# Identity products in TensorE's waits, and a reordered state-space prelude, in an eight-core layer stack

## The chip, the cores and the metric

One Trainium2 chip, all 8 of its cores; cores 0 to 3 are on one die, 4 to 7 on the other. Each core runs the same program on its own inputs: one of two sequences of 512 tokens, and one of its four blocks of 128 tokens as the block whose output it stores. The cores don't exchange anything. The metric is the device time of the slowest core, in microseconds.

## The reference, cut to what matters

A stack of four parts on x of shape (2, 512, 256), each followed by a residual sum and a layer norm:

```python
x = _layernorm(x + _L0_attn_ref(x, w_qkv, w_o))        # 16 heads of 16, causal softmax
x = _layernorm(x + _L0_ffn_ref(x, ...))                # 16 heads of 128 with rotary, then 4 experts, top 2, gelu
x = _layernorm(x + _L1_attn_ref(x, ...))               # state-space layer, below
x = _layernorm(x + _L1_ffn_ref(x, Wr, Wg, Wu, Wd))     # 8 experts, top 2, silu

# _L1_attn_ref
xn = x * rsqrt(mean(x * x) + EPS) * norm_w
x_inner, z = split(xn @ in_proj_w.T)                   # 512 channels each
xc = silu(conv(x_inner) + conv_b)                      # causal, 4 taps, per channel
x_ssm = xc @ x_proj_w.T                                # 16 of B, 16 of C, 1 of the step
dt = softplus(x_ssm[..., -1:] * dt_w + dt_b)
h = exp(dt_t * A) * h + (dt_t * u_t) * B_t             # 512 channels x 16 states, along the tokens
y_t = sum(h * C_t) + D_param * u_t
return (y * silu(z)) @ out_proj_w.T + residual
```

## The kernel before, in words

The program is written out by hand for each engine, in five blocks one after the other: A, the first attention; B, the second attention; M, its four experts; C, the state-space layer; D, the last eight experts. Each block (`nc.Block()`) has a function for each engine (SyncE issues all DMAs), and inside it semaphores (`wait_ge`, `then_inc`) order the engines. At the end of a block all engines meet before any goes on. Each engine executes its own instructions strictly in the order in which they are written; that order is what "moved" means below.

*The seams.* At the end of A, B and M the residual sum and the norm stand: VectorE takes statistics of four tiles of 128 tokens (L133, L135), POOL takes the power -0.5 (L155, L160), VectorE applies the norm (L146). At the end of A and B TensorE then transposes the normed tiles to channels x tokens (`transpose_tokens`, L173; 8 transposes against `ident`), ScalarE evacuates one half (L179, L183), VectorE the other (L190 to L196); products in F32R work on a high and a low part, `xh` and `xl`. In C the transposes stand at the block's start, and ScalarE (L1374) and VectorE (L1480) evacuate them.

*B.* TensorE projects queries and keys of head 0 (L640 to L642; six products of 512 columns for each), values (L653), then head 1. VectorE adds the bias and rotates (L851, L855), POOL adds the parts (L906), and the heads follow one another. At the end comes the output projection (L709).

*M.* The router's logits (L1027) go to VectorE and ScalarE (`route_shift`, `route_top`, `route_combine`; two Exp), which end in per-token weights. Meanwhile the experts' first products run (`ups`, L1039), then Gelu (L1091), the split (L1135, L1137) and the second products (`downs`, L1063).

*C.* TensorE: transposes, the input projection of four blocks m of 128 channels (L1270 to L1272, 24 products of 512 columns), the same for z on the last 128 tokens (L1279), then for each block m two products with `xc[m]`: L1287, the step's row, into bank 7, whose last increments `c_step`, and L1291, the rows of B and C, into bank 0, whose last increments `c_bc`. ScalarE makes the first tap (L1379), VectorE the three others (L1498), ScalarE silu (L1384) and silu of z (L1393). VectorE starts on the step (L1512) at `c_step`; ScalarE takes Abs, Exp and Ln for the softplus (L1400, L1404, L1420); VectorE makes `dt` and the reversed sums `reach` (L1531, L1536); POOL makes `du` (L1592).

The scan has 16 states n times 4 blocks, 64 steps q. ScalarE: `decay(q)` (L1452, Exp), `copy_b(n)` (L1427), `spread_diag(n)` (L1435, four small ones). TensorE: `spread_b`, `spread_c` (L1304, L1331: rows of B and C spread over the partitions), `drive(r)` (L1325), and `yacc`, the sum over states by products with the identity (L1356). VectorE: `arrive(q)` (L1546) and `scan(q)` (L1555). POOL: `drive(r)` (L1601) and `times_c(n)` (L1609). Memory for the 64 steps is shared: four PSUM banks that hold C's rows (`cb`, banks 2 to 5) serve as `IN_PSUM` and `TURNED` later, once ScalarE has copied them out to `cs` (L1469, `c_cs`). ScalarE's order at the scan's beginning: `copy_b(0)`, `spread_diag(0)`, then for each m the last block of `reach` (L1460) and, for m of 0 and 1, `copy_u(m)` (L1440), then the decays, with three copies of C after the second and one after the third.

After the scan: VectorE adds D times u and multiplies with silu(z) (L1566, L1570), TensorE projects (L1362), VectorE adds and norms, TensorE transposes (L1367); block D: logits (L1649), `ups` (L1659), `turn` (L1668), `downs` (L1675), with Silu on ScalarE (L1703).

A function of ScalarE needs its table in the engine; where the next function isn't in the loaded one, an ACT_TABLE_LOAD is placed right before it. In C that is before the first silu, the Exp of L1396, the first Ln and the first decay.

## Time and profile before

| | us |
|---|---|
| median of 3 runs | 528.0 |
| lowest, highest | 527.62, 550.13 |
| the profiled execution, whole | 528.74 |
| its span, first to last instruction, slowest core (core 2) | 526.7 |
| spans of the 8 cores | 517.5 to 526.7 |
| TensorE, VectorE, ScalarE, POOL busy in it | 430.5, 349.7, 280.8, 208.8 |

The profile is of one execution, on its slowest core. PE is TensorE's products, PEld its weight loads (beside PE), DVE is VectorE, ACT ScalarE, POOL GpSimd, SP SyncE. Times in views are microseconds from the span's start. The granted clock (PEclk) is a share of the full speed of TensorE: 1.00 is 2.4 GHz, 0.50 is 1.2 GHz. A row of a timeline gives start, length, engine, line of the kernel, operation, tiles, and in brackets the idle time of the engine before it with what ended it; a product's length holds its pipeline's tail, so consecutive ones overlap, and the pitch is read from start to start. An fp32 product counts as two records. A row of stretches gives from:to, its length, then the busy time and count of PE, PEld, DVE, ACT and POOL, the mean granted clock, the share of the DMA engines and GB/s.

### The profile page before, as it was taken

The page shows a single profiled execution, that of the slowest core. Times are in us where ns is not written, and L with a number is a line of the kernel's source. Part 1 is how long each engine was busy: PE and PEld are TensorE (multiplying, and loading weights), DVE is VectorE, ACT ScalarE, POOL GpSimd, SP SyncE. Part 2 cuts the span into 40 slices and gives each one's busy share as a digit, 9 for nine tenths or more (in the row PEclk, how much of TensorE's full clock was granted, in tenths as well). Part 3 has the DMA queues.
Part 4 walks back from the last instruction along what each step waited for, and adds up shares of the span by engine and source line. Part 5 has one row for each costly group of instructions (what it writes and reads, how often), then busy time and mean ns, then how long its engine had stood idle before and what let it go on. Part 6 is the DMA issues. An engine that isn't in the chain of part 4 may idle for free. (4 is left out here: it accounts for less than half of the span.)

```text
span 526.7 us, 7725 instructions; the slowest of 8 cores (517.5 to 526.7 us)
## 1 busy us (share of the span) xinstructions
PE 430.5 (82%) x2536; PEld 317.7 (60%) x2542; DVE 349.7 (66%) x786; ACT 280.8 (53%) x688; POOL 208.8 (40%) x170
## 2 busy tenths in 40 slices
PE   3999998848889889898898999699295587776696
PEld 1555655636667767677676887579172465553354
DVE  0376567457869898898987322586775688886421
ACT  0667668213456656656564430143257899995121
POOL 1000000317677666775664100042300988995000
PEclk9899889968989999999999999679688599999699
DMA  6700000012331021010100000410196000000000
GB/s 180 223 2 1 2 2 1 1 42 80 116 106 40 21 80 42 21 60 21 40 2 1 1 2 0 149 25 2 45 311 242 0 2 1 1 0 1 1 0 11
DMA packets 15884, 24.75 MB, mean 47 GB/s; under 512 B 4415, under 2 KB 8387, under 8 KB 15588
## 3 DMA queue, kind: packets, MB, share of 16 engines
q1 hardware_dynamic: 15844, 24.25, 14.5%
q8 instruction: 21, 0.34, 0.3%
q14 instruction: 19, 0.16, 0.1%
HBM read 24.11 MB, written 0.13 MB: 46 GB/s over the span
## 5 line engine op out<-in xcount | busy, mean ns | idle before, releaser
L805 ACT ACTIVATE b_pr<-psum,b_nmax 128x128 f32<-128x128 f32 (+1 forms) x64 | 33.8, 528 | 55.9 <-DVE b_nmax L872 55.7
L906 POOL TENSOR_TENSOR b_qk<-b_part 128x512 f32<-128x512 f32 x32 | 43.3, 1354 | 40.5 <-DVE b_part L855 40.3
L1325 PEld LDWEIGHTS psum<-c_diag,c_duT 128*128 128x128 f32 x256 | 32.9, 208 | 28.6 <-ACT c_diag L1435 24.9
L872 DVE TENSOR_REDUCE b_nmax<-psum 128x1 f32<-128x128 f32 (+1 forms) x64 | 31.3, 491 | 27.7 <-PE psum L671 26.4
L1325 PE MATMUL psum<-c_diag,c_duT 128*128 128x128 f32 x256 | 36.0, 298 | 16.7 <-ACT c_diag L1435 13.5
L855 DVE SCALAR_TENSOR_TENSOR b_part<-psum,b_bqk,b_rope 64x512 f32<-64x512 f32 x64 | 48.0, 750 | 2.1
L880 DVE TENSOR_SCALAR b_pr<-b_pr,b_rsum 128x128 f32<-128x128 f32 (+1 forms) x64 | 47.7, 746 | 2.3
L914 POOL TENSOR_TENSOR b_qk_l<-b_qk,b_qk_h 128x512 fp32r<-128x512 f32 x32 | 41.1, 1297 | 15.4 <-ACT b_qk_h L790 12.0
L1601 POOL TENSOR_TENSOR c_dbu<-c_du,c_bs 128x512 f32<-128x512 f32 x32 | 40.5, 1287 | 7.0 <-ACT c_bs L1427 6.4
L640 PE MATMUL psum<-xh,b_wqk_h 128*128 128x512 f32 x64 | 29.1, 455 | 15.8 <-DVE b_part L855 11.3
L523 DVE TENSOR_REDUCE a_nmax<-psum 128x2 f32<-128x256 f32 (+3 forms) x32 | 26.3, 822 | 22.3 <-PE psum L350 21.8
L563 POOL TENSOR_TENSOR b_wqk_l<-b_wqk,b_wqk_h 128x512 fp32r<-128x512 f32 x2 | 2.5, 1269 | 96.7 <-ACT b_wqk_h L474 96.7
L463 ACT ACTIVATE a_pr<-psum,a_nmax 128x128 f32<-128x128 f32 (+3 forms) x64 | 33.1, 524 | 5.7 <-DVE a_nmax L523 5.1
L709 PE MATMUL psum<-b_wo,b_attT 128*128 128x256 f32 x128 | 30.7, 390 | 2.2 <-ACT b_attT L783 2.2
L359 PE MATMUL psum<-ident,a_pr 128*128 128x128 f32 x160 | 25.2, 289 | 4.4 <-DVE a_prT L530 4.3
L679 PE MATMUL psum<-ident,b_pr 128*128 128x128 f32 x160 | 28.6, 277 | 0.0
L668 PE MATMUL psum<-b_qk_h 128*128 128x128 f32 (+1 forms) x64 | 25.9, 405 | 2.7 <-POOL b_qk_l L914 2.7
L851 DVE SCALAR_TENSOR_TENSOR b_part<-psum,b_bqk,b_rope 128x512 f32<-128x512 f32 x32 | 23.8, 743 | 5.5 <-PE psum L642 5.2
L709 PEld LDWEIGHTS psum<-b_wo,b_attT 128*128 128x128 f32 x128 | 24.1, 195 | 5.1 <-issue 2.3
L641 PE MATMUL psum<-xh,b_wqk_l 128*128 128x512 f32 x64 | 26.5, 413 | 0.0
L642 PE MATMUL psum<-xl,b_wqk_h 128*128 128x512 f32 x64 | 26.4, 413 | 0.0
L155 POOL TENSOR_TENSOR rstd<-var_eps,power 128x2 f32<-128x2 f32 (+1 forms) x4 | 2.6, 652 | 60.0 <-DVE var_eps L120 60.0
(255 smaller groups left out, 1233.0 us busy)
## 6 DMA issues: line engine op xcount, KB each, us to landing
b_wqk<-in_b_wqk SPq DMA_DIRECT2D x16, 256.0 KB, 2.9
d_up<-in_d_wup SPq DMA_DIRECT2D x8, 512.0 KB, 10.6
b_wv<-in_b_wv SPq DMA_DIRECT2D x8, 256.0 KB, 2.7
b_wo<-in_b_wo SPq DMA_DIRECT2D x1, 2048.0 KB, 8.6
d_dn<-in_d_wdn SPq DMA_DIRECT2D x8, 256.0 KB, 10.3
a_wqkv<-in_a_wqkv SPq DMA_DIRECT2D x4, 384.0 KB, 6.2
b_rope<-in_b_rope SPq DMA_DIRECT2D x1, 1024.0 KB, 7.6
m_up<-in_m_wup SPq DMA_DIRECT2D x4, 256.0 KB, 3.3
```

What stands on the lines that cost most here:

```text
L463: act.activation(pr[s % 6][:, 0:w], sc_of(u, n)[:, 0:w], ACT.Exp, bias=nmax[:, s:s + 1], scale=1.0, accum_out=ssum[:, s:s + 1]).then_inc(s ...
L640: pe.matmul(x[:, :], wh, xh[:, kt, :], start=(kt == 0), stop=False)
L679: ins = pe.transpose(tp[s % 2][:, j * P:(j + 1) * P], pr[s % (LAG + 1)][:, j * P:(j + 1) * P], ident[:, :])
L709: ins = pe.matmul(op[t][:, 0:D], attT[:, h, t * P:(t + 1) * P], wo[:, h, :], start=(h == 0), stop=(h == B_H - 1))
L805: act.activation(pr[s % (LAG + 1)][:, 0:w], sc[s % 2][:, 0:w], ACT.Exp, bias=nmax[:, s:s + 1], scale=1.0, accum_out=ssum[:, s:s + 1]).then ...
L855: ins = v.scalar_tensor_tensor(out=t[lo:lo + half_p, 1, :], in0=xb_of(h, c)[hi:hi + half_p, :], scalar=bqk[lo:lo + half_p, c, 1, h:h + 1], ...
L872: v.tensor_reduce(nmax[:, s:s + 1], sc[s % 2][:, 0:w], AX.X, ALU.max, negate=True).then_inc(sem("b_max"), 1)
L880: v.tensor_scalar(p, p, rsum[:, s - 1:s], None, ALU.mult).then_inc(sem("b_pr"), 1)
L906: pool.tensor_tensor(qk[c][:, :], part[c][:, 0, :], part[c][:, 1, :], ALU.add).then_inc(sem("b_qk"), 1)
L914: pool.tensor_tensor(qk_l[h % 2][c][:, :], qk[c][:, :], qk_h[h % 2][c][:, :].bitcast(F32), ALU.subtract).then_inc(sem("b_qk_lo"), 1)
L1325: ins = pe.matmul(TURNED[r % 3][:, j * P:(j + 1) * P], duT[k][:, j * P:(j + 1) * P], diag[n % 2][:, j, :], start=True, stop=True)
L1601: pool.tensor_tensor(dbu[r % 4][:, :], du[:, m, :], bs[n % 2][:, :], ALU.mult).then_inc(sem("c_dbu"), 1)
```

## The change

- A helper `keep_busy(pe, dst, n)` issues n products of the bf16 identity with the bf16 identity four times side by side (512 columns) into a PSUM bank that nobody reads then.
- It is called at the end of A (6 before the transposes, 15 behind), of B (8 and 12), of M (34), in C (10 behind the transposes, 7 behind the x products, 12 before the spreads, 6 before each of the last two sums of `yacc`, 10 before and 11 behind the output projection, 4 behind the last transposes).
- The x products go in another order of blocks.
- ScalarE gets two one-column activations of an unused result: Silu before the first tap, Exp behind the last Ln. A column of ones for them is set by POOL.
- ScalarE's beginning of the scan is written out in another order, with the four copies of C in the order of blocks 2, 0, 3, 1 between decays; the waits on `c_cs` follow.

```diff
+        def keep_busy(pe, dst, n):
+            for _ in range(n):
+                pe.matmul(dst[:, :], ident_bf[:, :], ident_bf[:, :].unsqueeze(1).to_broadcast([P, NT, P]),
+                          start=True, stop=True)
...
                     pe.wait_ge(sem("a_pre"), NT)
+                    keep_busy(pe, bank[5], 6)
                     transpose_tokens(pe, nrm, sem("a_nrm"), sem("a_turn2"))
+                    keep_busy(pe, bank[5], 15)
...
-                        act.wait_ge(sem("a_zeroed"), 2)
+                        act.wait_ge(sem("a_zeroed"), 3)
...
+                    pool.memset(one[:, :], 1.0).then_inc(sem("a_zeroed"), 1)
                     pool.memset(power[:, :, :], -0.5).then_inc(sem("a_zeroed"), 1)
...
                     out_project(NT - 1, range(4, B_H)).then_inc(sem("b_oproj"), 1)
+                    keep_busy(pe, bank[4], 8)
                     pe.wait_ge(sem("b_h"), NT)
                     transpose_tokens(pe, nrm, sem("b_nrm"), sem("b_turn2"))
+                    keep_busy(pe, bank[4], 12)
...
                     downs(MOE_B - 1)
+                    keep_busy(pe, bank[2], 34)
...
                     transpose_tokens(pe, nrm, sem("c_nrm"), sem("c_turn"), sem("m_kept"))
+                    keep_busy(pe, bank[3], 10)
...
-                    for m in range(KI):
+                    def step_row(m):
                         pe.wait_ge(sem("c_xc"), m + 1)
                         ins = pe.matmul(bank[7][:, :], wx[:, m, 2 * NS:ROWS].to_broadcast([P, P]), xc[:, m, :],
                                         start=(m == 0), stop=(m == KI - 1))
...
+                    def rows_of_bc(m):
+                        ins = pe.matmul(bank[0][0:2 * NS, :], wx[:, m, 0:2 * NS], xc[:, m, :],
+                                        start=(m == 0), stop=(m == KI - 1))
...
+                    step_row(0)
+                    rows_of_bc(0)
+                    step_row(1)
+                    step_row(2)
+                    rows_of_bc(1)
+                    step_row(3)
+                    rows_of_bc(2)
+                    rows_of_bc(3)
+                    keep_busy(pe, bb, 7)
                     pe.wait_ge(sem("c_rows"), 1)
...
                             if k:
-                                pe.wait_ge(sem("c_cs"), KI - 1)
+                                pe.wait_ge(sem("c_cs"), 1)
...
                         elif r == 2:
-                            pe.wait_ge(sem("c_cs"), KI)
+                            pe.wait_ge(sem("c_cs"), 3)
...
+                    keep_busy(pe, bb, 12)
                     pe.wait_ge(sem("c_sel"), 16)
                     pe.wait_ge(sem("c_split"), 1)
                     spread_b(0)
...
+                        if n == NS:
+                            pe.wait_ge(sem("c_bs"), NS)
+                        if n >= NS:
+                            keep_busy(pe, bb, 6)
                         if n >= 2:
                             pe.wait_ge(sem("c_hc"), n - 1)
...
+                    keep_busy(pe, bb, 10)
                     pe.wait_ge(sem("c_y"), 1)
...
                     ins.then_inc(sem("c_oproj"), 1)
+                    keep_busy(pe, bank[3], 11)
                     pe.wait_ge(sem("c_res"), 1)
...
                     ins.then_inc(sem("c_turn2"), 1)
+                    keep_busy(pe, bank[3], 4)
...
                         act.activation(xh[:, k, :], bank[k][:, :], ACT.Copy, scale=rmsw[:, k:k + 1]).then_inc(sem("c_hi"), 1)
+                    act.activation(unused[:, 0:1], one[:, :], ACT.Silu)
...
                         act.activation(LOGS[m][:, :], du[:, m, :], ACT.Ln, bias=1.0).then_inc(sem("c_l"), 1)
+                    act.activation(unused[:, 1:2], one[:, :], ACT.Exp)
...
-                        elif q % 2 and q > 1:
+                        elif q == 3:
                             act.wait_ge(sem("c_cs"), 2)
+                        elif q == 5:
+                            act.wait_ge(sem("c_cs"), 4)
...
+                    def last(m):
                         act.wait_ge(sem("c_dt"), m + 1)
                         act.activation(reach[:, m, LAST], dt[:, m, LAST], ACT.Copy).then_inc(sem("c_reach_last"), 1)
...
+                    copy_b(0)
+                    act.wait_ge(sem("c_nega"), 1)
+                    last(0)
+                    decay(0)
+                    spread_diag(0)
+                    last(1)
+                    copy_u(0, bank[1])
+                    last(2)
+                    decay(1)
+                    copy_u(1, bank[0])
+                    last(3)
+                    copy_c(2)
+                    decay(2)
+                    copy_c(0)
+                    decay(3)
+                    copy_b(1)
+                    copy_c(3)
+                    spread_diag(1)
+                    copy_c(1)
+                    for n in range(1, NS):
+                        decay(KI * n)
+                        if n + 1 < NS:
+                            copy_b(n + 1)
+                        decay(KI * n + 1)
+                        decay(KI * n + 2)
+                        if n + 1 < NS:
+                            spread_diag(n + 1)
+                        decay(KI * n + 3)
```

## Rows read from the trace of the kernel before

**Rows 1.** Span and mean granted clock of the slowest core

```profile
core 2: 526.7 us, clock 0.909
```

**Rows 2.** Stretches, core 2: length, busy us by engine, clock, DMA share, GB/s

```profile
109.00:120.00 11.00, 6.02 (x17) 4.40 (x17) 6.14 (x13) 1.41 (x2) 0.32 (x1) 0.53 0.31 91
331.00:342.00 11.00, 7.68 (x29) 6.56 (x29) 5.44 (x27) 2.02 (x5) 0.00 (x0) 0.53 0.50 169
372.00:387.00 15.00, 6.90 (x22) 5.50 (x22) 8.33 (x24) 3.90 (x8) 1.46 (x3) 0.54 0.41 124
390.00:400.00 10.00, 10.00 (x38) 3.87 (x36) 5.24 (x8) 5.54 (x9) 0.00 (x0) 1.00 1.02 393
403.00:424.00 21.00, 11.65 (x58) 10.16 (x60) 14.61 (x31) 19.18 (x41) 13.68 (x9) 0.51 0.02 7
430.00:480.00 50.00, 37.89 (x233) 27.75 (x236) 42.97 (x150) 50.00 (x111) 45.11 (x37) 1.00 0.00 1
485.00:503.00 18.00, 12.67 (x24) 6.25 (x24) 6.86 (x30) 1.88 (x3) 0.55 (x1) 0.62 0.00 1
```

**Rows 3.** TensorE at both clocks: start, length, instruction; then L1304 alone

```profile
383.46 0.63 PE L1270 MATMUL psum<-xh,c_win_h 128*128 128x512 f32 x1
...
383.89 0.63 PE L1271 MATMUL psum<-xh,c_win_l 128*128 128x512 f32 x1
...
387.46 0.39 PE L1270 MATMUL psum<-xh,c_win_h 128*128 128x512 f32 x1
...
387.69 0.40 PE L1271 MATMUL psum<-xh,c_win_l 128*128 128x512 f32 x1
...
L1304 PE MATMUL psum<-c_bcs,c_sel x10: 379/379/634, 414.7 to 467.7; 128*128 128x512 bf16 x10
```

**Rows 4.** Timeline, attention to attention: TensorE, then VectorE

```profile
108.59 0.67 PE L173 MATMUL psum<-ident,scratch 128*128 128x128 f32 x4 [1.88 <-DVE scratch L146]
...
115.35 0.76 PE L640 MATMUL psum<-xh,b_wqk_h 128*128 128x512 f32 x1 [4.42 <-PEq L273]
...
118.36 0.75 DVE L851 SCALAR_TENSOR_TENSOR b_part<-psum,b_bqk,b_rope 128x512 f32<-128x512 f32 x1 [3.47 <-PE psum L642]
```

**Rows 5.** Timeline, attention to experts: TensorE, then ScalarE

```profile
335.35 3.55 PE L1027 MATMUL psum<-m_wr,scratch 128*128 128x4 f32 x16 [3.07 <-PEq L601]
...
341.81 1.28 ACT L1091 ACT_TABLE_LOAD   x1
```

**Rows 6.** Timeline, experts to state space: TensorE, then VectorE

```profile
378.00 1.94 PE L173 MATMUL psum<-ident,scratch 128*128 128x128 f32 x8 [8.29 <-PEq L1012]
...
382.04 0.77 PE L1270 MATMUL psum<-xh,c_win_h 128*128 128x512 f32 x1 [2.10 <-DVE xl L1480]
...
385.86 8.99 DVE L1498 SCALAR_TENSOR_TENSOR c_xc<-psum,c_cw,c_xc 128x511 f32<-128x511 f32 x12 [2.90 <-ACT c_xc L1379]
```

**Rows 7.** Timeline, state-space prelude: TensorE, VectorE, then ScalarE twice

```profile
392.19 1.07 PE L1287 MATMUL psum<-c_xc,c_wx 128*128 128x512 f32 x2
...
399.47 0.81 DVE L1512 TENSOR_SCALAR c_dt<-psum,c_cols 128x512 f32<-128x512 f32 x1 [4.62 <-PE psum L1287]
...
412.84 0.60 ACT L1440 ACTIVATE c_duT<-psum 128x512 f32<-128x512 f32 x1 [1.08 <-PE psum L1309]
...
421.16 0.73 ACT L1452 ACTIVATE c_decays<-c_reach,c_nega 128x512 f32<-128x512 f32 x1
```

**Rows 8.** Timeline, end of the scan and last stage, TensorE

```profile
484.79 1.82 PE L1356 MATMUL psum<-c_hc,ident 128*128 128x512 f32 x2 [1.79 <-POOL c_hc L1609]
...
488.56 3.63 PE L1362 MATMUL psum<-c_wout,c_gz 128*128 128x256 f32 x8 [1.94 <-DVE c_gz L1570]
...
494.65 0.44 PE L1367 MATMUL psum<-ident,res 128*128 128x128 f32 x2 [2.46 <-DVE res L1580]
...
496.86 8.02 PE L1659 MATMUL psum<-d_up,scratch 128*128 128x512 f32 x12
...
504.94 1.88 PE L1659 MATMUL psum<-d_up,scratch 128*128 128x512 f32 x4
```

More of the change, by code:

```diff
@@ L113, in build_program @@
         wts = sb("wts", [P, NT, 2])
+        one = sb("one", [P, 1])
+        unused = sb("unused", [P, 4])
         def norm_var(v, own, tiles, var, scale=None):
@@ L1453, in decay, with copy_c @@
                                        scale=nega[:, m, n:n + 1]).then_inc(sem("c_da"), 1)
[L1455 to L1458 removed]
+                    def last(m):
                         act.wait_ge(sem("c_dt"), m + 1)
                         act.activation(reach[:, m, LAST], dt[:, m, LAST], ACT.Copy).then_inc(sem("c_reach_last"), 1)
[L1461 to L1470 removed]
+                    def copy_c(i):
+                        act.wait_ge(sem("c_cb"), 4 * i + 4)
+                        act.activation(cs[:, 4 * i * P:4 * (i + 1) * P], cb[i][:, :], ACT.Copy).then_inc(sem("c_cs"), 1)
+                    copy_b(0)
[20 more added lines that the diff above has]
+                        if n + 1 < NS:
                             copy_b(n + 1)
[L1472 removed]
+                        decay(KI * n + 1)
+                        decay(KI * n + 2)
+                        if n + 1 < NS:
                             spread_diag(n + 1)
+                        decay(KI * n + 3)
                 @blk.vector
```

23 lines of the change are left out of this document (4 added, 19 removed).

## The prediction

> **What bounds the kernel now.** I read the clock of each core first, then the busy time in stretches around the places where one stage hands over to the next, then the instructions there in order of time. The slowest core spans 526.7 us at a mean granted clock of 0.909 [rows 1]. The stretches show where the missing share is: 109 to 120, 331 to 342, 372 to 387, 403 to 424 and 485 to 503 us have granted clocks of 0.53, 0.53, 0.54, 0.51 and 0.62, so 1.2 GHz most of the time, while a dense stretch such as 390 to 400 has 1.00, 2.4 GHz [rows 2]. In each, TensorE had been idle for microseconds before. What it pays is in the pitch of the same products: start to start 0.43 us (383.46 to 383.89) at the lower clock and 0.23 us (387.46 to 387.69) at the higher one [rows 3].
>
> The path changes its engine. Between stages all engines meet, and VectorE's norm comes last. After that TensorE's first products release VectorE (it idles 3.47 us for them at 118.36) [rows 4]; in the state-space stage TensorE comes first, then VectorE's convolution, then TensorE's x products, then ScalarE, which is busy 50.00 of 50 us from 430 to 480 [rows 2]; in the last stage it is TensorE alone. So a gain in the steady scan needs ScalarE; a gain at a seam goes through.
>
> **The sum, part by part.** All against the profiled execution: 526.7 us of span, 528.74 us in all, 0.7 us above the median of 528.0.
>
> *Price of what is added.* keep_busy's product streams 512 bf16 columns. Such products take 379 ns at the median and 634 ns at most, tails included; the other 512-column products take 0.39 and 0.63 us at pitches of 0.23 and 0.43 us [rows 3]. The bf16 record is 0.01 us shorter, so I take 0.22 us, and 0.43 at the lower clock. Nobody reads the results: such a product costs only by being still queued on TensorE when the next real one is ready, or by delaying the meeting of the engines.
>
> *Attention to attention (6, then 15).* The transposes end and TensorE idles 4.42 us until 115.35 [rows 4]. 6 x 0.22 = 1.3 us stand in the 1.88 us of idle before the transposes at 108.59, 15 x 0.22 = 3.3 us in the 4.42. Both fit. With the higher clock the last transposes end some 0.4 us earlier, VectorE's evacuation behind them with it. The first projection, 6 products, takes 6 x 0.20 = 1.2 us less, and VectorE, which idled for it, starts its rotation 1.6 to 1.8 us earlier; POOL's additions follow it. I take **1.8 us**. Bounds: -2 (the 15 run at 0.43, 6.4 us, and end 2.0 us after 115.35) to 2.5 (the second head's projection comes early as well).
>
> Here a rule of the Trainium skill can be weighed, though the sum doesn't use it. The row of 109 to 120 shows the clock low from its beginning, with transposes running [rows 2, 4], which agrees with the Trainium skill, "TensorE: Matmul & The Clock Gate", Part 4, by which transposes don't count as activity the way products do. By it the clock could fall in spite of the 6, and the 15 would begin at half clock and raise it while they run; they would overrun by about 0.5 us, and the seam would give 1.3 instead of 1.8 us.
>
> *Attention to experts (8, then 12).* 8 x 0.22 = 1.8 us stand before the transposes, where the norm's chain leaves about as much; 12 x 0.22 = 2.6 us in the 3.07 us before 335.35 [rows 5]. The router's 16 records there take 3.55 us, each set by its weight load at the lower clock; at the higher one half, 1.75 us less. Behind them is a chain: shift, exponential, top two, a second exponential, a table load of 1.28 us at 341.81, the first Gelu [rows 5]; ScalarE and VectorE are then on the path until about 350. With 0.3 us from the transposes I take **2.1 us**. Bounds: -2.1 (12 at 0.43) to 4.3 (a later fall near 348, in which 24 products of 256 columns pay 0.09 us each, goes too; nothing in the edit reaches it, so I leave it out).
>
> *Experts to state space (34, then 10).* The 34 run straight on behind the last expert at the full clock, 34 x 0.22 = 7.5 us in 8.29 us of idle [rows 6]. The 8 transposes take 1.94 us; at the full clock 1.0, so 0.9 less. The 10 take 2.2 us, about the idle of 2.10 us before 382.04. The first projection gives 6 x 0.20 = 1.2 us more, and VectorE's chain of 12 taps, 8.99 us from 385.86, runs 2.1 us earlier [rows 6]. But the x products are held by TensorE: of the 24 products from 382.04 on, the first ten or so ran at 0.43 (2.0 us more than at 0.23), so the x products can start 0.9 + 2.0 = 2.9 us earlier than 392.19 [rows 7].
>
> *x products by blocks.* Nothing waits between them: seven stand between 392.19 and VectorE's start at 399.47 [rows 7], 1.0 us each. The step's last one moves from 7th to 6th place: 1.0 us. VectorE idles 4.62 us for exactly that one. The rows of B and C stay in 8th place, and their first use comes after three VectorE operations of 0.8 us: covered. The fourth block must be there earlier: the taps end at 385.86 + 8.99 - 2.1 = 392.7, its silu at 393.3, and place 6 begins at 394.3. With that cover gone it would cost up to 1 us. To the step: **3.9 us**; bounds 1.0 (the clock not held) to 4.9.
>
> *Tables and C copies.* Silu's table load moves into ScalarE's idle time before the first tap: it was covered before, so 0. Exp's load moves from before the first decay to behind the last logarithm. On ScalarE's queue the copy of B, the diagonals and the copies of u stand behind it, and TensorE's transposes of u wait for that copy of B. Before, ScalarE idled twice in this part for those transposes, 1.08 us at 412.84 being the longer wait [rows 7]. In the new order the first decays stand in those gaps, and one operation of about 0.2 us is added, so the fifth decay, 421.16 [rows 7], comes earlier by less than the two waits. The first drives get duT and diagonals some 1 us later than before, but VectorE waits for decays then, as before. I take **0.8 us**; bounds -1 (the second drive's wait for a C copy becomes the last one) to 1.6. The 7 and 12 products there (1.5 and 2.6 us) lie beside VectorE's split of B and C and the logarithms: 0. ScalarE, full until the scan's end, hands all this on. On the queues of SP and POOL nothing moves but a first memset of one column, long before its use.
>
> *Scan's end and last stage (6, 6, 10, 11, 4).* The last sum, 484.79, two records in 1.82 us, takes 0.9 less; the output projection, 8 records in 3.63 us, 1.7 less; transposes and router 0.5 less; 12 records of ups in 8.02 us, against 1.88 for 4 afterwards (0.43 each), 2.7 less [rows 8]. The ups bound that stage: VectorE has routed before the third is done. From 5.8 us I take 0.2 for the 10, whose 2.2 us stand in 1.94 before 488.56; the 11 (2.4) fit the 2.46 us before 494.65, the 4 (0.9) the meeting: **5.6 us**. Bounds: -4 (6, 10, 11 and 4 at 0.43 overrun by 1.2, 2.3, 2.2 and 0.8 us, less what still gains) to 6.
>
> The sum: 1.8 + 2.1 + 3.9 + 0.8 + 5.6 = 14.2 us, so 514.5 us for such an execution and 513.8 at the median. Of eight counts that fit within 0.1 to 1 us some will overhang, and the fall of the clock is not in step with the program: I give 0.7 us back. **Forecast: 514.5 us**, 0.974 of before.
>
> **The rivals.**
>
> A. *Only what ScalarE and TensorE hand on returns.* In the stages behind the two seams before attention and experts, VectorE and POOL set the pace, and their 3.9 us vanish: 528.0 - (3.9 + 0.8 + 5.6) = 517.7 us. For it: in the scan TensorE is busy 37.89 of 50 us and nothing waits for it [rows 2]; attention could be like that. Against: VectorE idled 3.47 us for TensorE at 118.36 [rows 4], and the chain behind the router has no slack.
>
> B. *The clock falls all the same in each seam*, in the transposes and in the short idle around the meeting, and about half of the 12.4 us that the clock gives (14.2 less 1.0 and 0.8) is lost: 528.0 - 1.8 - 6.2 = 520 us. For it: the fall before 109 came after less than 2 us of idle [rows 4].
>
> C. *Identity products don't hold the clock* (the other side, and that the change doesn't do what it says). Then each runs at 0.43 us once the clock has fallen: 15 overrun by 2.0, 12 by 2.1; of the 34 the last 21 or so, behind a fall near 372 [rows 2], take 9.0 us and end 3.4 us late, the 10 behind them 2.2, the tail's four 6.5. That is 16.2 us, less 1.8 for x products and copies: 542 us. It decides from the point at which more than 7 of the 12 run at half clock (3.07 / 0.43). Against it: dense products of other kinds raised the clock in every such place, and the 34 follow straight on a full stage. For it: no row shows such products alone, and 403 to 424, which has the bf16 spreads in it, stayed at 0.51 [rows 2].
>
> D. *A busier TensorE makes the chip give less clock where TensorE alone sets the pace*: some 50 us, the later experts, the state-space projections and the last stage. Rows bound the loss by nothing (390 to 400: 1.00 [rows 2]) and by twice the time; a quarter more there gives 514.5 + 12 = 526.5 us, not faster by 2%.
> The Trainium skill, "TensorE: Matmul & The Clock Gate", Part 1, speaks for D: once three cores of a die run dense products, the clock goes to 13/16; by that figure the 50 us would grow by 11.5. The trace disagrees so far: all eight cores run this program, and the dense 10 us stand at 1.00.
>
> **Chances.** Forecast 0.63 (by itself 509 to 517), A 0.14, B 0.12, C 0.06, D 0.05. A measurement of this kernel tells about 2% from no change: 517.4 us. Faster by more: 0.62 of the forecast, 0.07 of A, 0.02 of B, 0.71 in all; within 2%: 0.01, 0.07, 0.10 and D's 0.05, 0.23; slower: C, 0.06. The range goes from 508.5, where the later fall near 348 goes too and nothing overhangs, to 521.5, which holds A and B and leaves out C and D.
>
> **What would show it.** The same stretches at or near 1.00, except 403 to 424; mean clocks near 0.95; the first rotation, the first Gelu, the step's first use and the last ups earlier by 1.8, then 3.9, 7.8 and 14 us in all; keep_busy products 0.22 us apart that end before TensorE's next wait does. Wrong if they stand 0.43 apart, if the meetings wait for TensorE, if its gain reappears as idle time of VectorE or ScalarE, or if the fifth decay comes no earlier after the last logarithm than before.

## The result, and the profile after

The median after the change is 513.3 us (512.11 to 514.26, 4 runs), and the ratio to the kernel before is 0.9724, 95% interval 0.9687 to 0.9761. The plain median of before beside these runs, 539.07, holds two disturbed executions (550.13 and 550.33 beside 527.62 and 528.0) and is no base for a ratio. The forecast was 514.5 us and 0.974. The profiled execution took 514.26 us, with a span of 512.3 us on core 6.

The cores first: span, and mean granted clock.

```profile
core 0: 512.2 us, clock 0.963
...
core 2: 508.1 us, clock 0.925
core 3: 508.2 us, clock 0.921
...
core 6: 512.3 us, clock 0.963
core 7: 504.7 us, clock 0.971
```

All clocks have risen from 0.91 or so [rows 1], but cores 2 and 3 stand apart at 0.92; that is new, and has a part of its own below. The same stretches as in [rows 2], core 6 of the kernel after; columns as there:

```profile
107.00:118.00 11.00, 8.70 (x41) 4.94 (x42) 7.19 (x19) 1.41 (x2) 1.11 (x1) 1.00 0.13 47
329.00:340.00 11.00, 10.41 (x49) 7.56 (x49) 7.00 (x34) 4.18 (x7) 0.00 (x0) 0.84 0.57 189
370.00:385.00 15.00, 14.02 (x78) 9.79 (x75) 10.77 (x23) 8.11 (x13) 0.47 (x3) 1.00 0.56 160
...
400.00:417.00 17.00, 10.68 (x61) 9.00 (x62) 13.21 (x31) 16.87 (x39) 15.93 (x11) 0.80 0.02 6
420.00:470.00 50.00, 38.10 (x236) 27.75 (x236) 42.93 (x147) 50.00 (x111) 45.59 (x37) 1.00 0.00 1
475.00:493.00 18.00, 17.14 (x65) 8.77 (x65) 7.96 (x33) 3.47 (x8) 0.86 (x2) 1.00 0.00 1
```

Clocks of 0.53, 0.53, 0.54 and 0.62 have become 1.00, 0.84, 1.00 and 1.00, and the prelude's 0.51 (403 to 424), which the prediction expected to stay, 0.80. The steady scan (420 to 470) is what it was: ScalarE full, 50.00 of 50 us. So the change did what it says, and the question is what each seam handed on. The instructions, core 6, in order of time:

```profile
107.31 1.47 PE L169 MATMUL psum<-ident_bf 128*128 128x512 bf16 x6 [0.52 <-DVE pre L557]
108.61 0.72 PE L181 MATMUL psum<-ident,scratch 128*128 128x128 f32 x4
...
110.49 3.40 PE L169 MATMUL psum<-ident_bf 128*128 128x512 bf16 x15
115.33 0.47 PE L651 MATMUL psum<-xh,b_wqk_h 128*128 128x512 f32 x1 [1.43 <-PEq L281]
117.07 0.75 DVE L864 SCALAR_TENSOR_TENSOR b_part<-psum,b_bqk,b_rope 128x512 f32<-128x512 f32 x1 [2.37 <-PE psum L653]
325.93 1.89 PE L169 MATMUL psum<-ident_bf 128*128 128x512 bf16 x8
329.41 2.75 PE L169 MATMUL psum<-ident_bf 128*128 128x512 bf16 x12
332.75 1.98 PE L1040 MATMUL psum<-m_wr,scratch 128*128 128x4 f32 x16 [0.59 <-PEq L612]
337.64 1.28 ACT L1105 ACT_TABLE_LOAD   x1
365.51 7.51 PE L169 MATMUL psum<-ident_bf 128*128 128x512 bf16 x34
373.96 1.07 PE L181 MATMUL psum<-ident,scratch 128*128 128x128 f32 x8 [0.94 <-PEq L1025]
374.86 2.32 PE L169 MATMUL psum<-ident_bf 128*128 128x512 bf16 x10
377.23 0.47 PE L1285 MATMUL psum<-xh,c_win_h 128*128 128x512 f32 x1
```

Fifteen identity products last 3.40 us, 0.22 each with the last one's tail, and leave TensorE idle for 1.43 us before 115.33; twelve last 2.75 and leave 0.59 before 332.75. In the first seam three numbers show what came of it. The first transposes begin at 108.61 (108.59 before) and the first projection at 115.33 (115.35 before [rows 4]): on these two cores the meeting of the engines ends when it ended. VectorE's rotation, behind six products, begins at 117.07 and not at 118.36 [rows 4]. Over all eight cores the first projection stands 8.9 us behind A's last output product before and 8.8 after: on five cores the transposes ended 0.3 us sooner and the meeting with them, on the other three they had already run at the full clock, and core 6's own meeting took 0.15 us longer than those of the others. So 0.1 us of the gain lies ahead of the meeting and 1.3 us in the products behind it.

The last part, core 6, TensorE; it answers to [rows 8]:

```profile
475.37 1.12 PE L1391 MATMUL psum<-c_hc,ident 128*128 128x512 f32 x2 [0.33 <-POOL c_hc L1669]
...
478.49 1.94 PE L1398 MATMUL psum<-c_wout,c_gz 128*128 128x256 f32 x8
480.27 2.54 PE L169 MATMUL psum<-ident_bf 128*128 128x512 bf16 x11
482.89 0.44 PE L1404 MATMUL psum<-ident,res 128*128 128x128 f32 x2
483.16 1.03 PE L169 MATMUL psum<-ident_bf 128*128 128x512 bf16 x4
...
484.64 0.58 PE L1709 MATMUL psum<-d_wr,scratch 128*128 128x8 f32 x4 [0.45 <-PEq L1264]
485.07 5.40 PE L1719 MATMUL psum<-d_up,scratch 128*128 128x512 f32 x12
```

1.82 us have become 1.12, 3.63 have become 1.94, 8.02 have become 5.40. The 11 products show no idle time before 482.89: they end as the transposes become ready. The last four are too many. Core 2 of the kernel before has, where the last stage's router starts:

```profile
496.02 0.99 PE L1649 MATMUL psum<-d_wr,scratch 128*128 128x8 f32 x4 [0.93 <-PEq L1250]
```

There the router stood 1.37 us behind the last transposes (494.65 [rows 8]) and 0.48 us behind VectorE's copy of them, for which the engines' meeting waited. Now it stands 1.75 us behind them (482.89 to 484.64), 0.85 us behind that copy and 0.45 us behind the end of the four products: the meeting waits for TensorE. All eight cores show it, 1.40 us before and 1.75 after in the mean, so the four cost 0.4 us.

By milestones, each the start of an instruction, mean over the 8 cores of one trace (the changes are taken before rounding):

| from, to | before | after | change | forecast |
|---|---|---|---|---|
| last output product of A, first rotation of B | 11.9 | 10.5 | -1.4 | -1.8 |
| to the last output product of B | 209.1 | 208.9 | -0.3 | 0 |
| to the router | 7.1 | 7.0 | -0.1 | |
| to Gelu's table load | 6.5 | 4.8 | -1.6 | -2.1 (with the line above) |
| to the last expert product | 27.0 | 27.1 | +0.1 | 0 |
| to the first state-space projection | 12.6 | 11.8 | -0.8 | -0.9 |
| to VectorE's first tap | 3.8 | 2.5 | -1.3 | -1.2 |
| to the step's first use | 13.5 | 11.8 | -1.7 | -1.8 |
| last Ln to last decay | 72.5 | 71.0 | -1.5 | -0.8 |
| last decay to the last expert product of D | 41.4 | 36.4 | -5.0 | -5.6 |

The second line is a mean of two kinds of core: the two at the low clock took 211.2 and 211.3 us for it, the other six 208.1 in the mean, 1.1 us less than before.

### The profile page after: what moved, and what is told of

Its sections match the earlier page's. It is cut to its first block and busy times, and to the rows that moved or that the text cites. A ratio compares the mean times of both kernels' runs of the same rounds, so it can differ in the third digit from the quotient of the medians.

```text
span 512.3 us, 8015 instructions; the slowest of 8 cores (504.7 to 512.3 us)
## 1 busy us (share of the span) xinstructions
PE 446.7 (87%) x2683; PEld 321.4 (63%) x2683; DVE 352.4 (69%) x786; ACT 281.2 (55%) x690; POOL 208.5 (41%) x171
## 5 line engine op out<-in xcount | busy, mean ns | idle before, releaser
L893 DVE TENSOR_SCALAR b_pr<-b_pr,b_rsum 128x128 f32<-128x128 f32 (+1 forms) x64 | 50.4, 787 | 2.3
L1355 PEld LDWEIGHTS psum<-c_diag,c_duT 128*128 128x128 f32 x256 | 31.6, 200 | 28.3 <-ACT c_diag L1476 28.2
L1355 PE MATMUL psum<-c_diag,c_duT 128*128 128x128 f32 x256 | 34.6, 290 | 16.4 <-ACT c_diag L1476 15.8
L651 PE MATMUL psum<-xh,b_wqk_h 128*128 128x512 f32 x64 | 28.5, 445 | 13.2 <-DVE b_part L868 11.8
L169 PE MATMUL psum<-ident_bf 128*128 128x512 bf16 x141 | 32.6, 379 | 0.5 <-DVE pre L557 0.5
L367 PE MATMUL psum<-ident,a_pr 128*128 128x128 f32 x160 | 26.3, 299 | 4.6 <-DVE a_prT L540 4.5
## 6 DMA issues: line engine op xcount, KB each, us to landing
b_wo<-in_b_wo SPq DMA_DIRECT2D x1, 2048.0 KB, 10.5
```

The costliest lines, as they stand in the source:

```text
L169: pe.matmul(dst[:, :], ident_bf[:, :], ident_bf[:, :].unsqueeze(1).to_broadcast([P, NT, P]), start=True, stop=True)
L651: pe.matmul(x[:, :], wh, xh[:, kt, :], start=(kt == 0), stop=False)
L893: v.tensor_scalar(p, p, rsum[:, s - 1:s], None, ALU.mult).then_inc(sem("b_pr"), 1)
L1355: ins = pe.matmul(TURNED[r % 3][:, j * P:(j + 1) * P], duT[k][:, j * P:(j + 1) * P], diag[n % 2][:, j, :], start=True, stop=True)
```

## The experiments

What the measured ratios can't split, the milestones can: they repeat to about 0.1 us from kernel to kernel where nothing was edited and no core ran at 0.81, except in the second attention and in the experts, where single falls of the clock come on different cores and the means differ by up to 1 us.

### Without the products, and the products alone

no_keep takes every `keep_busy` out of the changed kernel and leaves the new order of the x products and ScalarE's new order; keep_only puts the helper and its calls alone into the kernel before.

```diff
# no_keep, against the changed kernel
-                    keep_busy(pe, bank[5], 6)
                     transpose_tokens(pe, nrm, sem("a_nrm"), sem("a_turn2"))
-                    keep_busy(pe, bank[5], 15)
...
# keep_only, against the kernel before: the reverse, at all twelve places
+                    keep_busy(pe, bank[5], 6)
                     transpose_tokens(pe, nrm, sem("a_nrm"), sem("a_turn2"))
+                    keep_busy(pe, bank[5], 15)
...
```

> All identity products are taken out of the changed kernel; the new order of the x products, the two early table loads and the new order of ScalarE at the scan's beginning stay. Theory (the identity products hold the clock and carry most of the gain): the granted clocks at the seams are those of before (0.53 or so), and only the other parts remain, 1.0 us for the x products and 0.8 to 1.5 us for ScalarE's order: about 525.5 to 526 us, 0.995 to 0.997 of before. Rival (the reordered state-space prelude carries a good half): 520 us or less, under 0.985.

> The kernel before with the identity products alone, at the same places and in the same numbers; the order of the x products, of the tables and of ScalarE's first decays is the one of before. Theory: 0.978 of before (516.3 us), 2 to 3 us behind the changed kernel; the step's first use comes 2.9 us earlier than before instead of 3.9. Rival (the parts need one another, for instance the 7 and 12 products in the prelude delay TensorE where ScalarE waits in the old order): 0.985 or more.

Measured: no_keep 525.63 us, 0.9932 (0.9900 to 0.9964); keep_only 517.21 us, 0.9763 (0.9693 to 0.9834). In no_keep all seam intervals are those of before; only the step (-1.3) and the decays (-1.5) gain. In keep_only all the others have the values of the changed kernel (-1.4, -1.6, -0.8, -1.3, tail -5.0), the step -0.5 and the decays 0. So the products give 1.4 + 1.6 + 0.8 + 1.3 + 0.5 + 5.0 = 10.6 us and the two orders 2.8, together 13.4; the changed kernel has 13.6. The ratios agree within their intervals: 0.7% and 2.4% against 2.8%. No_keep, core 6, shows the low clocks back; in the first stretch the fall comes later on this core, so that the row has 0.76:

```profile
108.00:122.00 14.00, 7.09 (x28) 5.54 (x29) 9.02 (x21) 1.41 (x2) 1.38 (x2) 0.76 0.28 78
332.00:347.00 15.00, 11.69 (x40) 9.79 (x40) 9.14 (x37) 5.48 (x9) 1.54 (x2) 0.54 0.49 153
373.00:388.00 15.00, 7.36 (x23) 5.95 (x24) 8.33 (x24) 5.82 (x10) 1.46 (x3) 0.54 0.47 133
483.00:501.00 18.00, 12.68 (x25) 6.38 (x25) 6.84 (x30) 1.88 (x3) 0.55 (x1) 0.55 0.00 1
```

### Transposes in place of products

The prediction weighed a rule by which transposes don't hold the clock. keep_turns puts two fp32 transposes of the identity where one product stood.

```diff
         def keep_busy(pe, dst, n):
             for _ in range(n):
-                pe.matmul(dst[:, :], ident_bf[:, :], ident_bf[:, :].unsqueeze(1).to_broadcast([P, NT, P]),
-                          start=True, stop=True)
+                for half_of in range(2):
+                    pe.transpose(dst[:, half_of * P:(half_of + 1) * P], ident[:, :], ident[:, :])
```

> The changed kernel, but each identity product is replaced by two fp32 transposes of the identity, which take TensorE about as long (0.11 us each at the full clock). Theory A (what holds the clock is that TensorE runs anything at all): as the changed kernel, 0.972. Theory B (transposes don't hold the clock as products do, as the Trainium skill, TensorE: Matmul & The Clock Gate, Part 4, has it): granted clocks of about 0.5 at the seams as before, the transposes at 0.21 us each overrun their gaps by some 16 us in all, and the time is 540 us or so, 1.02 or more of before.

Measured: 515.82 us, 0.975 (0.9681 to 0.9819), and every interval as in the changed kernel. Core 6 of keep_turns, one instruction group and three stretches:

```profile
106.97 3.44 PE L170 MATMUL psum<-ident 128*128 128x128 f32 x30
```

```profile
103.00:114.00 11.00, 8.68 (x62) 7.35 (x61) 7.07 (x18) 1.41 (x2) 1.11 (x1) 1.00 0.14 34
366.00:380.00 14.00, 13.10 (x92) 11.69 (x91) 9.91 (x20) 7.02 (x10) 0.35 (x2) 1.00 0.65 184
472.00:490.00 18.00, 17.50 (x87) 11.74 (x86) 7.34 (x30) 3.81 (x9) 0.55 (x1) 1.00 0.01 2
```

Thirty transposes last 3.44 us, as long as the 15 products, and the clock stays at 1.00 through three seams; in the fourth, 325 to 336, it is 0.84, as with the products. So in [rows 4] it wasn't the kind of instruction that had let the clock fall, but the idle time around it. The Trainium skill, "TensorE: Matmul & The Clock Gate", Part 4, says that the full clock doesn't engage for transposes, since they don't count as busy time in the same way; this kernel disagrees, at 1.00 in three seams with transposes as the only filling.

### Too many products

over_m doubles the 12 behind B's transposes, behind which TensorE idled for 0.59 us.

```diff
-                    keep_busy(pe, bank[4], 12)
+                    keep_busy(pe, bank[4], 24)
```

> The changed kernel with 24 instead of 12 identity products behind the transposes ahead of the experts. The 12 end some 0.5 us before the engines meet. Theory: 12 x 0.22 = 2.6 us less 0.5: the router starts 2.1 us later behind the last output projection of the second attention (9.1 instead of 7.0 us), all else shifts by that, 515.5 us. Rival (the products run at 0.43 us because the clock falls in the transposes): 4 us or more.

Measured: 521.43, 521.73 and 523.85 us, 528.3 for the kernel before beside them, so 0.987 to 0.992, without an interval. Core 6:

```profile
325.45 5.34 PE L169 MATMUL psum<-ident_bf 128*128 128x512 bf16 x24
331.24 1.92 PE L1040 MATMUL psum<-m_wr,scratch 128*128 128x4 f32 x16 [0.45 <-PEq L612]
```

The last output product of B to the router takes 9.5 us and not 7.0. Between the train's end (330.79) and the router 0.45 us are left even now, as behind the four products of the last stage, which I take for the meeting itself; of the 0.59 before 332.75 in the changed kernel only 0.14 were free. 12 x 0.22 = 2.64, less 0.14, is the 2.5 measured. That is the price of products that overhang; the expectation had 2.1, with 0.5 us taken for free. Against 0.972 the kernel lost 1.5 to 2%, 8 us or more; in the trace the rest of it stands on two cores at a low clock, told below.

### The x products' order

no_xorder gives the x products their old order in the changed kernel.

```diff
-                    step_row(0)
-                    rows_of_bc(0)
-                    step_row(1)
-                    step_row(2)
-                    rows_of_bc(1)
-                    step_row(3)
-                    rows_of_bc(2)
-                    rows_of_bc(3)
+                    for m in range(KI):
+                        step_row(m)
+                        rows_of_bc(m)
```

> The changed kernel with the x products in the order of before (step and rows of B and C block by block). Theory: the step's last product is 7th again, so VectorE's first use comes 1.0 us later behind the convolution's start (12.8 instead of 11.8 us), and all behind it too. Rival (another product or silu 3 is late instead): less than 0.3 us.

Measured: 514.43 us in a single run, and in its trace (core 4, VectorE) the interval from the first tap to the step:

```profile
378.71 8.99 DVE L1553 SCALAR_TENSOR_TENSOR c_xc<-psum,c_cw,c_xc 128x511 f32<-128x511 f32 x12 [1.62 <-ACT c_xc L1413]
391.67 2.25 DVE L1567 TENSOR_SCALAR c_dt<-psum,c_cols 128x512 f32<-128x512 f32 x3 [3.96 <-PE psum L1303]
```

12.96 us, in the changed kernel 11.78 (379.76 to 391.54 on core 6), before 13.61 (385.86 [rows 6] to 399.47 [rows 7]). Over all cores the order gives 1.2 us (forecast 1.0), and since the whole of "to the step" is 3.8, the clock gave 2.6 (forecast 2.9).

### ScalarE's order and its tables

late_tables drops the two one-column activations, so that the tables load where the first silu and the first decay need them. old_act keeps them and puts ScalarE's old order back.

```diff
# late_tables
-                    act.activation(unused[:, 0:1], one[:, :], ACT.Silu)
-                    act.activation(unused[:, 1:2], one[:, :], ACT.Exp)
# old_act (cut)
-                    last(0)
-                    decay(0)
-                    spread_diag(0)
...
+                    spread_diag(0)
+                    for m in range(KI):
+                        act.wait_ge(sem("c_dt"), m + 1)
+                        act.activation(reach[:, m, LAST], dt[:, m, LAST], ACT.Copy).then_inc(sem("c_reach_last"), 1)
+                        if m < 2:
+                            copy_u(m, bank[1 - m])
...
```

> The changed kernel without the two activations of an unused result, so that Silu's table is loaded right before the first silu and Exp's right before the first decay again; ScalarE's new order stays. Theory (what was gained is idle time filled; ScalarE is then without a gap either way): from the last logarithm to the last decay 71.0 us as in the changed kernel (72.5 before), within 0.2 us, and the step's first use unmoved. Rival (the early loads carry the gain): 72.3 us or more.

> The changed kernel with ScalarE's order and waits at the scan's beginning put back to those of before; both tables are still loaded early. Theory (the early Exp load falls into the time in which ScalarE waited for the transposes of u, so it fills the same idle time): 71.3 us from the last logarithm to the last decay, 0.3 us more than the changed kernel. Rival (the order carries the 1.5 us): 72.3 us or more.

Measured in a single run each: 512.16 and 514.07 us. The last Ln to the last decay: 72.5 us before, 72.0 in old_act, 71.0 in the changed kernel, 70.8 in late_tables. So loading early gives 0.5 with the old order, as a load fills idle time there, and nothing, rather 0.2 lost, with the new one; the order gives 1.0 beside early loads, and 1.7 without them. Old_act keeps two waits (core 3); in the changed kernel (core 6) there is none between 400.49 and 411.75:

```profile
399.97 0.60 ACT L1481 ACTIVATE c_duT<-psum 128x512 f32<-128x512 f32 x1 [0.40 <-PE psum L1339]
...
402.08 0.60 ACT L1468 ACTIVATE c_bs<-psum 128x512 f32<-128x512 f32 x1 [0.51 <-PE psum L1334]
```

```profile
398.31 2.16 ACT L1459 ACTIVATE psum<-c_du 128x512 f32<-128x512 f32 x4
400.49 1.28 ACT L1461 ACT_TABLE_LOAD   x1
401.78 0.20 ACT L1461 ACTIVATE unused<-one 128x1 f32<-128x1 f32 x1
...
411.75 0.71 ACT L1495 ACTIVATE c_decays<-c_reach,c_nega 128x512 f32<-128x512 f32 x1
```

From Ln to the fifth decay it is 13.44 us; before, it was 14.91, with the wait of [rows 7] and its smaller neighbour inside: 1.76 us of idle gone, 0.2 us of one-column activation and its like added.

### Products between the experts

In the experts stage the clock falls in every core of the changed kernel, near 348 on core 6. more_m puts two products before each of four small ones there; the wait that it adds (`m_hid`) is met 3 us earlier.

```diff
+                        pe.wait_ge(sem("m_hid"), 1)
...
+                            keep_busy(pe, up[0], 2)
```

> The changed kernel with two more identity products ahead of each of the four products of the experts' second biases (8 in all, 1.8 us), where TensorE idles 0.7 us and then runs small products, and behind which the clock is at 1.2 GHz for 3.4 to 6.8 us in every core (345 to 352 in core 6). Theory: the fall goes, 24 products of 256 columns take 0.12 instead of 0.21 us, TensorE is the bound from there to the experts' end, and 1.5 to 2.2 us are gained: 0.969 of before. Rival (VectorE's additions and split set the pace there, or the 1.8 us delay them): no change against the changed kernel, 0.972, or 1 us more.

Measured: 515.69 us, 0.9739 (0.9652 to 0.9827). From Gelu's table load to the last expert product it is 29.4 us in the mean and not 27.1. On three of the eight cores the fall is gone, and even they took 27.2 us, against 26.7 on cores of the changed kernel that have a short one; on three others it lasts longer than on any core of the changed kernel, and they took 31.7. Core 1, of these, then core 0, without the fall:

```profile
338.00:357.00 19.00, 18.32 (x68) 12.22 (x68) 12.26 (x22) 6.12 (x11) 6.24 (x4) 0.72 0.15 47
```

```profile
331.00:350.00 19.00, 18.32 (x98) 13.40 (x98) 15.92 (x32) 7.44 (x12) 6.24 (x4) 0.97 0.17 56
```

Both show TensorE busy 18.32 of 19 us, but 68 instructions against 98. So the expected 1.5 to 2.2 us aren't there to be had even where the clock holds. What is queued ahead of real work in a stage that has no room for it costs a little at the high clock, and several microseconds where the clock falls all the same.

### Two cores at 0.81, and the first attention

In the trace after, cores 2 and 3 run the whole second attention at a third level of the clock. Core 2, then core 1:

```profile
115.00:270.00 155.00, 150.56 (x757) 120.38 (x755) 127.12 (x242) 90.24 (x233) 106.09 (x85) 0.81 0.19 51
```

```profile
116.00:270.00 154.00, 139.23 (x792) 110.03 (x791) 136.54 (x249) 91.17 (x237) 107.33 (x85) 0.98 0.17 54
```

The records give 0.93 for 114 to 115 and 0.81 from 115 on until 273. On core 2 the 15 products end at 108.4 and the second attention's first projections start at 109.7, at the full clock, so the low clock comes 6 us behind the train, in dense work of the program itself. It costs the two cores 3.2 us: 211.2 and 211.3 us to the last output product against 207.4 to 208.6 on the other six. One theory blames the 15 products, the other chance. no_a takes the two calls at the end of A out.

```diff
-                    keep_busy(pe, bank[5], 6)
                     transpose_tokens(pe, nrm, sem("a_nrm"), sem("a_turn2"))
-                    keep_busy(pe, bank[5], 15)
```

> The changed kernel without the 6 and 15 identity products at the end of the first attention; all others stay. Theory: the seam's 1.4 us (means over the eight cores) come back, so the first rotation is again 12.0 us behind the first attention's last output projection instead of 10.5, and nothing else moves: 514.7 us. Beside it a question: in the profiled execution of the changed kernel two cores of a die ran the second attention (114 to 273 us) at a granted clock of 0.81, which costs them 3.2 us there. Theory P: the products at this seam, which all cores run at nearly the same time right before, bring that on, and without them no core has it. Rival: it comes with any kernel in which TensorE works more, and is still there in about half of the executions.

Measured: 515.52 us, 0.9776 (0.9755 to 0.9798). No core at 0.81 in five executions; but the rotation is as late as before (12.0 us), the second attention takes 209.6 us where the changed kernel's six cores at the full clock took 208.1, and the time is no better. So the low clock goes with the products at A's end. On a core that keeps its clock they are worth 3.0 us, 1.5 in the seam and 1.5 behind it; on a core at 0.81 the 3.2 us take that back.

A second loss sits in the first attention: the clock falls there on some cores near 20, 34, 55 or 75 us, each fall makes its end about 2 us later, and the three cores with three or four falls (0, 4 and 6) are the slowest of the trace. heads adds two products behind the scores in A (16 in all); heads_no_a does so without the 21 at A's end; heads_7 with 7 in place of the 15.

```diff
# heads, heads_no_a and heads_7: behind the scores of a head, in A
+                        if u < PAIRS_A and at < 2:
+                            keep_busy(pe, xb, 2)
...
# heads_no_a besides
-                    keep_busy(pe, bank[5], 6)
-                    keep_busy(pe, bank[5], 15)
# heads_7 besides
-                    keep_busy(pe, bank[5], 15)
+                    keep_busy(pe, bank[5], 7)
```

> The changed kernel with two more identity products behind the first and the second scores of each of the four head groups of the first attention (16 in all, into the bank of the projections, which is free there), where TensorE waits 0.4 to 0.8 us. In the changed kernel the end of the first attention comes at 100.7 to 106.5 us over the cores, and the late cores are those with two to four falls of the clock in it (around 20, 35, 55 and 75 us), which the change doesn't touch. Theory (the slowest core is slow by these falls, and products in the short waits hold the clock there too): all cores end the first attention at 100 to 102 us, no fall in it, and the slowest core gains 4 us: 509 us, 0.964 of before. Rival (the 0.4 us delay the transposes, or the falls come all the same): 513 us or more.

> The last kernel without the 6 and 15 products at the end of the first attention. Theory: as in the run without them, no core has the granted clock of 0.81 in the second attention, and the first rotation comes 1.5 us later: 510.5 us, 1 to 1.5 us behind the last kernel, unless cores at 0.81 are then its slowest, in which case the two are equal. Rival (what brings the 0.81 on is that all cores run the same dense products close together, which the more even first attention makes likelier): 0.81 in this kernel as well.

> The kernel with products in the group heads of the first attention, and at that attention's end 6 and 7 instead of 6 and 15. Theory (what brings on 0.81 in pairs of cores is the length of the train of products that all cores run together before the second attention starts dense): with half of it no core or few have 0.81, the clock still holds, the rotation comes 10.5 to 11 us behind the last output projection, and the kernel beats both: 511 us, 0.967 of before. Rival 1 (any train there does it): 0.81 in about half of the executions, as with 15. Rival 2 (7 are too few to hold the clock): as without them, 12.0 us, 512.5 us.

Measured: heads 515.21 us, 0.9738 (0.9709 to 0.9768); heads_no_a 512.49, 0.9705 (0.9685 to 0.9725); heads_7 511.75, 0.9681 (0.9669 to 0.9694). The first attention ends at 101.4 to 103.2 us on the cores of heads (100.7 to 106.5 in the changed kernel) and at 101.0 to 102.6 on those of heads_7. Core 1 in A, first the changed kernel, then heads_7:

```profile
54.00:59.00 5.00, 5.00 (x78) 3.76 (x78) 2.50 (x6) 3.11 (x12) 0.00 (x0) 0.82 0.00 0
75.00:79.00 4.00, 4.00 (x59) 2.97 (x55) 2.21 (x5) 2.18 (x11) 0.00 (x0) 0.83 0.00 2
```

```profile
54.00:59.00 5.00, 5.00 (x84) 3.72 (x76) 2.66 (x7) 3.57 (x15) 0.00 (x0) 1.00 0.00 0
75.00:79.00 4.00, 4.00 (x59) 2.97 (x58) 2.14 (x6) 2.93 (x11) 0.00 (x0) 1.00 0.02 4
```

In all three the falls in the first attention are gone, as expected, but not the time that was expected of it: 509 us for heads, 510.5 for heads_no_a. Heads has cores at 0.81 in all six executions and gives back what it won: its profiled execution has cores 0 and 1 at a mean clock of 0.874 and spans of 518.8 and 519.0 us, while its cores 2 to 5 take 505.3 to 507.0; this execution and one like it (521.05 and 521.37 us) aren't in the ratio. With 7 products no core went to 0.81 in the five executions of the ratio, and the seam keeps part of its gain (11.4 us to the rotation, between 12.0 and 10.5): they don't hold the clock throughout, on core 1 it is 0.51 from 111 to 114. heads_7 is the fastest kernel of the study, by ratio 0.4% ahead of the changed one; the two were measured in different sets of executions, and their intervals just touch (0.9694 and 0.9687). On one chip, side by side, heads_no_a is ahead of heads by 0.3%, the other way than expected. In heads_7's set no kernel with 15 products ran, so that 7 avoid the low clock where 15 bring it on is likely, and not shown side by side.

## Why the prediction came out as it did

The forecast was 514.5 us and the median is 513.3; the ratios are 0.974 and 0.972, the range holds it, and "faster by over 2%" came true. The mechanism was right: the products hold the clock, and TensorE's waits at the seams pass on what it gives. The forecast's sum was 14.2 us less 0.7; the milestones give 13.6. But the total agrees better than its terms, and three steps failed: what ScalarE's new order gives (0.8 us, measured 1.5), what the transposes ahead of the meetings give (0.4 and 0.3 us, measured 0.1 and 0.1), and that the last four products fit into their meeting (they cost 0.4 us).

- *Attention to attention, 1.8: 1.4 in the seam.* The step that failed is "the last transposes end some 0.4 us earlier, VectorE's evacuation behind them with it". It was read from core 2, where they did, by 0.3; on three of the eight cores the transposes had run at the full clock before too, and in the mean the meeting ended 0.1 us sooner. The 1.2 us of the projection came. Not in the sum, and only in its bound, are the 1.1 us by which the second attention itself got shorter on the six cores that kept their clock.
- *Attention to experts, 2.1: 1.7.* The same step failed: of the 0.3 from the transposes 0.1 came (7.1 us to the router before, 7.0 after), since they had run at the full clock on half of the cores. The router's products went from 3.55 to 1.98 us, 1.6 for the 1.75 forecast, and the chain behind them had no slack, as argued.
- *To the step, 3.9: 3.8, with errors inside that cancel.* 2.6 from the clock (forecast 2.9) and 1.2 from the order (forecast 1.0, one pair of products).
- *ScalarE, 0.8: 1.5, the largest miss in proportion.* "Comes earlier by less than the two waits" took half of their 1.76 us where nearly all of it was gone. It is the order that gains; the early load costs 0.2 beside it.
- *Scan's end and last stage, 5.6: 5.0.* The last sum gave 0.7 (1.82 to 1.12 us) and not 0.9; the output projection (1.7) and the ups (2.6) came as worked out. The router gave 0.4 of the 0.5 for transposes and router, and "the 4 (0.9) the meeting" failed: they end after VectorE's copy, the meeting waits for them, and the 0.4 is gone. The prediction had named this as a sign of being wrong ("if the meetings wait for TensorE").
- *The 0.7 for overhang*: 0.4 of it is that last meeting; the other groups overhang by no more than 0.1 us in the rows above. Not foreseen was the 3.2 us of two cores at 0.81; it hardly reaches the result here, since those cores (508.1 and 508.2 us) weren't the slowest. The slowest core gained 14.4 us of span (526.7 to 512.3) and the mean of the milestones 13.6, as the slowest core is another one.

So the total held partly by luck: 0.4, 0.4 and 0.6 us too much in three terms stand against 0.7 too little in ScalarE's and the 0.7 held back, and in the mean over the cores the 1.1 us that six of them won in the second attention are taken back in good part by the two at 0.81.

Of the rivals, A falls (behind the first two seams the stages take no longer than before, -0.3 and +0.1 us, so the 1.4 and 1.6 us are handed on); B falls (the clocks are 1.00, 0.84, 1.00, 1.00); C falls, even for transposes. D is true in part and in another place: some cores are granted less clock in the dense second attention, but the state-space projections and the last stage kept 1.00 in the trace of the changed kernel. The Trainium skill, "TensorE: Matmul & The Clock Gate", Part 1, describes the level, 13/16, which these traces show as 0.81, and gives it to a whole die while the load lasts; here it is two cores of a die, the other two beside them at 0.98 under the same program.

## What to carry to other kernels

When a profile shows a clock near 0.53 around each meeting of the engines, fill TensorE's waits with operations that nobody reads, and count them by the wait: 0.22 us each, and none past the end of the wait, since 12 too many cost 2.5 us and even 4 in the last meeting cost 0.4. Count the wait up to the work that ends it, and not up to the next product of TensorE: a meeting has 0.45 us of its own. Read the price of the low clock on every core and not on one, as the same transposes stood at the full clock on some. Then read each core's clock afterwards: in these runs a long train at one seam went with a pair of cores at 0.81 for the next 150 us, and the kernel with a shorter one (7 for 15, and 16 products in the first attention) had the best ratio.

## What the runs showed of the hardware

*A third level of the clock, by pairs of cores.* One, two or three of the pairs 0, 1; 2, 3; 4, 5; 6, 7 run at 0.81 while the rest of the chip doesn't. Of the executions compared here, of kernels with the 15 products (or 30 transposes) at A's end, 19 of 24 had such pairs, and in one more all eight cores were low; of those without them or with 7, 0 of 25; of the kernel before, 1 of 38. Where there is no trace this is read from the mean clocks: with the train 0.926 or less on such cores and 0.954 or more on the others. In the traces the level starts 5.5 to 7.1 us behind the train's end, in the first projections of the second attention. It can be had elsewhere: over_m has it on cores 6 and 7 behind its train of 24 before the experts, core 5 beside them not (core 6, then core 5):

```profile
337.00:497.00 160.00, 146.18 (x664) 97.97 (x670) 117.43 (x324) 103.31 (x209) 81.19 (x63) 0.79 0.18 57
```

```profile
340.00:500.00 160.00, 135.73 (x702) 90.67 (x701) 118.52 (x326) 105.77 (x217) 81.19 (x63) 0.96 0.17 54
```

Cores 6 and 7 have spans of 519.3 and 519.5 us against 507.2 to 514.0 on the others. This lasted some 160 us and cost 9: from the router to D's last expert product they took 183.2 us, the other six 173.5 to 174.2. But the 24 aren't needed for it: cores 0 and 1 of heads, with the 12 of the changed kernel there, have the same (0.79 for 337 to 497 on core 0), and cores 2 and 3 of old_act, with no longer train than the changed kernel, run the last stage at 0.81 (486 to 510 on core 2). The link of trains with this level is counted, not explained. With the train the second attention starts at the full clock, without it at half; whether the train sets the level off or the dense projections at full clock behind it, no run here separates. Why two cores share it, and why the 34 products before the state-space stage had it in no trace, stay open too.
